# A fused image-and-text block with a selective scan: image tokens of one group in every step in place of two groups' in every second

### What does this kernel compute?

```python
patches = _patchify(x, 16)                                  # 64 x 36 x 768
proj = jnp.einsum('bnf,df->bnd', patches, W) + b
h = jnp.concatenate([cls, proj], axis=1) + pos_enc
h = jnp.concatenate([h, txt], axis=1)                       # 64 x 114 x 256
h = h + attn(layernorm(h))                                  # selective scan
h = h + ffn(layernorm(h))                                   # gated FFN, routed rows
...
# attn, in short:
xi, z = split(u @ W_in)
xc = silu(causal_conv(xi) + conv_b)
dt, Bm, Cm = split(xc @ W_x)
delta = softplus(dt @ W_dt + b_dt)
h_t = exp(delta_t * A) * h_(t-1) + delta_t * Bm_t * xc_t    # 512 channels x 16 states
y = sum_n(h_t * Cm_t) + xc * D
out = (y * silu(z)) @ W_out
```

### Which lines change?

The tokens of one group are made in each step, for group i+2 in step i, even or odd: 12 products of 72 columns instead of 144. VectorE adds the position terms for that one group. The patches of group i+3 are loaded in step i, once the tokens of group i+2 are made; ahead of the first step the patches of group 2 alone are loaded, no longer those of 3 too. The products that center the tokens wait for their own group's tokens alone, and no longer for the bank themselves, since the token products have waited for it in the same step.

```diff
@@ SyncE, before_first @@
                         sp.wait_ge(tok_mm, 2)
                         load_patches(2)
-                        load_patches(3)
                         sp.wait_ge(cent_mm, 2)
                         load_text(2)
@@ SyncE, body(i) @@
-
-                        if i == -2:
-                            sp.wait_ge(tok_mm, 1)
-                            load_patches(1)
-                        elif i % 2 == 1 and runs(i + 3):
+                        if runs(i + 3):
                             sp.wait_ge(tok_mm, i + 3)
                             load_patches(i + 3)
-                            load_patches(i + 4)
                         if runs(i + 1):
                             sp.wait_ge(dbl_ev, i + 2)
@@ TensorE @@
                     def center(g):
-                        if g >= 2 and g % 2 == 0:
-                            pe.wait_ge(img_done, g + 2)
-                        else:
-                            pe.wait_ge(img_done, g + 1)
-                            bank_c(g)
+                        pe.wait_ge(img_done, g + 1)
                         pe.wait_ge(txt_in, 16 * SEQ * (g + 1))
@@ TensorE, body(i), in unit k @@
-                            if k == 0 and i % 2 == 0 and runs(i + 2):
-                                tokens(i + 2, 2)
+                            if k == 0 and runs(i + 2):
+                                tokens(i + 2, 1)
@@ VectorE, body(i), in unit k @@
-                            if k == 3 and i % 2 == 0 and runs(i + 2):
+                            if k == 3 and runs(i + 2):
                                 image_tokens(i + 2)
-                                image_tokens(i + 3)
```

### Where does the old version spend its time?

The page is one execution under the profiler, slowest core; times in us unless marked ns, Lnnn a source line. Parts: engine busy times, 40 slices in busy tenths (PEclk is TensorE's granted clock), DMA queues, the critical chain, the costliest instruction groups (busy, mean ns, idle before and its releaser), DMA issues.

```text
span 1778.0 us, 27104 instructions
## 1 busy us (share of the span) xinstructions
PE 1475.8 (83%) x9464; PEld 1039.4 (58%) x9464; DVE 1582.9 (89%) x1387; ACT 1329.4 (75%) x3100; POOL 1569.1 (88%) x782
## 2 busy tenths in 40 slices
PE   7768888888887888888988888888888888887588
PEld 6545656555655656556666655666565656554355
DVE  2589999999999999999999999999999999999935
ACT  2577788787887888787777878878787888786644
POOL 1689999999999999999999999999998999998804
PEclk9888999998999999999998989999998999996899
DMA  3767755555666555656575555666655555656110
GB/s 112 149 129 190 155 128 114 122 120 131 136 131 141 127 125 116 127 121 146 120 152 122 119 114 125 136 135 132 141 128 117 117 126 127 137 117 137 35 34 15
DMA packets 194138, 217.94 MB, mean 123 GB/s; under 512 B 93979, under 2 KB 184485, under 8 KB 193490
## 3 DMA queue, kind: packets, MB, share of 16 engines
q1 hardware_dynamic: 193234, 215.04, 55.1%
q0 software_dynamic: 576, 1.17, 0.3%
q10 hardware_dynamic: 192, 0.01, 0.0%
HBM read 169.92 MB, written 46.62 MB: 122 GB/s over the span
## 4 chain that ended last, share of the span: by engine, by line
POOL 30%; DVE 30%; issue 15%; ACT 12%; PE 11%; DMA 2%; SPq 1%; DVEq 0%; ACTq 0%; POOLq 0%
POOL xr L1629 18%; DVE psum L1302 12%; DVE xr L1302 12%; POOL xr L1637 10%; ACT psum L1005 4%; DVE xr L1311 2%; PE psum L789 2%; DVE vv L1373 2%; PE psum L613 2%; PE psum L790 2%; ACT soft L1053 1%; ACT soft L1057 1%; PE psum L704 1%; ACT soft L1061 1%; ACT L1127 1%
## 5 line engine op out<-in xcount | busy, mean ns | idle before, releaser
L1629 POOL TENSOR_TENSOR xr<-u,bbc 128x912 f32<-128x912 f32 x512 | 1078.9, 2137 | 15.0 <-DMA u<-u_scratch 15.0
L1005 ACT ACTIVATE psum<-delta,a_neg 128x228 f32<-128x228 f32 x2048 | 805.6, 440 | 216.4 <-DVE xr L1311 184.8
L1302 DVE TENSOR_TENSOR_SCAN psum<-psum,xr 128x912 f32<-128x912 f32 x320 | 655.8, 2049 | 66.3 <-ACT psum L1005 54.6
L1637 POOL TENSOR_TENSOR xr<-xr,cbc 128x912 f32<-128x912 f32 x192 | 408.5, 2128 | 35.4 <-DVE xr L1302 32.5
L1302 DVE TENSOR_TENSOR_SCAN xr<-psum,xr 128x912 f32<-128x912 f32 x192 | 392.1, 2042 | 0.0
L718 PE MATMUL psum<-xr,fold 128*32 128x228 f32 x4096 | 299.2, 390 | 85.4 <-POOL xr L1637 59.0
L1311 DVE TENSOR_TENSOR xr<-psum,cbc 128x912 f32<-128x912 f32 x320 | 353.6, 1105 | 11.5 <-DVE psum L1302 0.5
L613 PE MATMUL psum<-xh,win 128*128 128x228 f32 x1024 | 227.6, 372 | 64.1 <-ACT xs L1036 33.5
L613 PEld LDWEIGHTS psum<-xh,win 128*128 128x128 f32 x1024 | 195.6, 196 | 95.8 <-ACT xs L1036 44.2
L718 PEld LDWEIGHTS psum<-xr,fold 128*32 128x32 f32 x4096 | 97.4, 113 | 222.3 <-issue 85.7
L668 PE MATMUL psum<-xi,conv_d 128*128 128x228 f32 x1024 | 210.9, 358 | 0.0
(11 more groups left out here) (201 smaller groups left out, 1656.3 us busy)
## 6 DMA issues: line engine op xcount, KB each, us to landing
delta<-delta_scratch SPq DMA_DIRECT2D x256, 228.0 KB, 6.4
u<-u_scratch SPq DMA_DIRECT2D x256, 228.0 KB, 4.2
bbc<-bc_scratch SPq DMA_DIRECT2D x128, 114.0 KB, 2.5
u_scratch<-u SPq DMA_DIRECT2D x64, 228.0 KB, 4.8
cbc<-bc_scratch SPq DMA_DIRECT2D x128, 114.0 KB, 2.7
delta_scratch<-delta SPq DMA_DIRECT2D x64, 226.0 KB, 5.6
out<-ob SPq DMA_DIRECT2D x32, 228.0 KB
h_scratch<-h SPq DMA_DIRECT2D x31, 228.0 KB
```

The costliest lines, as they stand in the source:

```text
L1005: ins = nc.scalar.activation(slot(k)[:, j * TOK:(j + 1) * TOK], delta4[:, c // 2, j, c % 2], ACT.Exp, scale=a_neg[:, c, j, n:n + 1])
L1302: nc.vector.tensor_tensor_scan(x if k in ON_POOL else slot(k), slot(k), x, 0.0, ALU.mult, ALU.add).then_inc(scan_done, 1)
L1629: nc.gpsimd.tensor_tensor(xr[:, k % XRING], u4[:, c // 2, :, c % 2], bbc[:, p, n].unsqueeze(1).to_broadcast([P, J, TOK]), ALU.mult).then_i ...
L1637: nc.gpsimd.tensor_tensor(xr[:, k % XRING], xr[:, k % XRING], cbc[:, p, k % NI].unsqueeze(1).to_broadcast([P, J, TOK]), ALU.mult).then_inc ...
```

### How long did it take before?

| what | value |
|---|---|
| time, median of 3 runs (lowest to highest) | 1781.32 us (1778.06 to 1785.29) |
| the profiled execution | 1780.39 us, span 1778.0 us |
| busy: VectorE / GpSimd / TensorE / ScalarE | 1582.9 / 1569.1 / 1475.8 / 1329.4 us |
| chain that ended last | GpSimd 30%, VectorE 30%, issue 15%, ScalarE 12%, TensorE 11% |
| mean granted clock of TensorE | 0.93 of full speed |
| granted clock from 841 to 852 us, in an odd step | 0.53 |
| granted clock from 892 to 901.5 us, in an even step | 1.00 |
| token matmuls (L628) | 57.7 us busy in all, 408 instructions |

### What was predicted before the run?

VectorE and GpSimd, sharing a step's 16 units, were taken as the bound; 8 to 11 us back from the long steps and 2 us in the first made about 11, 1781.3 to 1770 us, 8 times in 10 between 1760 and 1787.

### Faster or slower?

The kernel now needs 1.1% less time.

The kernel with one group's tokens in every step takes 1762.08 us (median of 4 runs, 1758.7 to 1765.2) against 1781.97 us before; the ratio is 0.9893, 95% interval 0.9873 to 0.9914. The profiled execution has a span of 1759.5 us, 18.5 us less than the 1778.0 of before.

The account below looks back on a forecast made before the run.

Parts of the forecast that it names:

- chain: Steps without tokens: TensorE's clock falls, the time-step projection takes 3.37 us in place of 1.77, softplus and bound engines wait.
- the share that comes back: Steps that get tokens now: half to two thirds of some 16 us lost comes back, 8 to 11 us.
- a thinner filling: 24 matmuls of 72 columns fill the same TensorE gap in every step, less densely; 8 to 11 us expected back.
- more gaps: In the step without tokens TensorE has more gaps and its granted clock falls to its lower level.
- The halved tokens: TensorE's 24 token matmuls of 72 columns in each step: 1.6 to 2.9 us, as the weight loads stay the same.
- The first step: TensorE waits 7.08 us there for two patch loads; with one to wait for, an estimated 2 us less.
- Transfers that only spread: Patch loads, one group in each step: they only spread, with no gain counted for them.
- The other side: Halved tokens no longer hold the clock: 15 steps at 50.19 lose 1 to 2 us each, about 1800 us; slower by over 0.5%: 0.17.

### Why was the prediction right, and where it was not?

The main cause, stated outright: in 10 of 14 odd steps of the kernel before, TensorE's granted clock fell to 0.50 (1.2 GHz) between about 18 and 22 us after the step's start. That is where the feed-forward output and the time-step projection run, and VectorE, which with GpSimd sets the length of a step, waits for what follows from them. Each such step took 51.11 to 52.56 us in place of 50.18. With tokens in every step the clock never falls in that stretch, steps 3 to 29 take 50.18 to 50.20 us, and the odd ones give back 16.1 us of the 18.5 between the two profiled spans.

- The forecast: 1770 us, within 1760 to 1787, faster by over 0.5%. Measured: 1762.08 us, inside the range, 2 us above its lower end. Direction and chain held: the long steps were odd ones, without tokens, and the time-step projection at half the clock made them long (3.37 us against 1.77). The forecast read the odd steps from one of 52.20 us, though; of the 14, four were as short as the even ones.
- Mis-sized was the share that comes back: half to two thirds of 16 us, 8 to 11, was forecast, and the odd steps gave back 16.1. The forecast took a thinner filling to give a part. It does not go by parts: with 24 useless matmuls of 72 columns (2.79 us) in the odd steps of the kernel before, and nothing else changed, it took 1763.78 us, ratio 0.9900; with 12 of them (1.45 us) it took 1784.58, ratio 1.0009. A step either has the fall between 18 and 22 us or has it elsewhere; with it a step lost 0.9 to 1.2 us when the clock came back after 3 to 4 us, and 2.0 to 2.4 when it stayed down for some 10.
- Half wrong was the mechanism behind it, that the tokens hold the clock up. They do not: before the change the clock fell in 13 of the 14 even steps too, though they had tokens, but there not between 18 and 22 us; after the change it still falls in 26 of 28 steps, in each later than 22 us, behind the projection's start, where it costs next to nothing. With a gap of about 2 us in place of the tokens, no work at all, the kernel took 1767.83 us, ratio 0.9916: in 12 of the 14 odd steps the fall then came in the gap or right behind it, 9 to 12 us after the step's start, ahead of the chain. In the two others the fall came between 18 and 22 us after all, and the same order of work took 52.41 and 52.58 us. So a later place for TensorE's work is not the cause by itself, and the clock's mean is no measure of it: that run's mean granted clock was 0.927, with 0.929 before and 0.946 after the change.
- What the tokens do change is the stretch ahead of that chain, from 14 to 18 us of a step. TensorE worked 1.0 of these 4 us in each of the ten long odd steps before, and 2.5 in every step from 3 to 29 after the change; with half the useless matmuls it still worked 1.3 to 1.6, and with the gap 3.2 to 4.0 in the 12 short odd steps and 2.0 in the two long ones. So the forecast's "more gaps" in the steps without tokens was right; where in the step they lay it left out.
- The halved tokens were estimated at 1.6 to 2.9 us, since the weight loads stay; they take 2.79, against 3.10 with twice the columns. The Trainium skill says in "TensorE: Matmul & The Clock Gate", section "Back-to-back issue gap", that in a stream of weight loads and matmuls the spacing is set by both. The trace agrees: with as many weight loads, a matmul of 72 columns takes 116 ns and one of 144 columns 129.
- The first step: an estimated 2 us for one patch load less to wait for. The wait fell from 7.08 to 4.95 us, the matmuls behind it took 5.39 us in place of 4.86, and at step 2 the kernel was 1.8 us ahead. That the shorter wait put it ahead is not shown: four other kernels kept both loads ahead of the first step, with waits of 6.67 to 7.22 us, and two of them came to step 2 about as early (at 162.1 us with the 24 useless matmuls and at 162.2 with the patches loaded one group a step; before the change at 163.8, after it at 162.0), two did not (164.1 with 12 useless matmuls, 163.7 with the gap). That this term came out may be luck.
- Transfers that only spread were taken to be worth nothing. With the patches loaded one group a step and nothing else changed, the kernel took 1779.18 us, ratio 0.9981 (0.9963 to 0.9998), with 11 of 14 odd steps still long.
- The other side, some 1800 us with both kinds of step long, did not come: no even step from 2 to 28 has the fall between 18 and 22 us, before or after. The step near the end that has no tokens in either kernel has the clock down there in both, and stayed long: 52.76 us before, 52.75 after.

Of the clock the Trainium skill says, in the same page, section "HAM oscillation — how this bites in real kernels", that idle time of TensorE between bursts makes its clock fall anew in every turn of a loop. The trace agrees in that the fall comes again and again (in 26 of 28 steps after the change), and the run with the gap bears on the idle time: with it the clock fell 9 to 12 us after the start of 12 of 14 odd steps, in the kernel before of 4.

Open stays why the fall comes where it does in a given step: with half the useless matmuls three of 14 odd steps had no fall between 18 and 22 us, with the gap two had it, and no run shows what sets them apart from the others. The step near the end without tokens shows the same: 52.76 us before the change, it took 51.15 with the 24 useless matmuls and 49.78 with the gap, although neither was put into that step. It was not tried whether the filling works at other places of the step.

### What carries over to other kernels?

When steps of a pipeline have different lengths, line up the steps by an instruction that runs once in each and read the granted clock in stretches of 2 us: it shows which fall of TensorE's clock lies on the critical chain and which is nearly free. Then read how long TensorE works in the few us ahead of that chain. What is worth changing is where TensorE's sparse stretch lies against that chain, and not the mean clock; useful work spread evenly over the steps, even at 90% of the cost for half the columns, did it here. The gain was not in proportion to the work moved: 24 useless matmuls in each odd step gave back all of these steps' loss, 12 gave back nothing.

### What did the runs show of the hardware that was not expected?

- TensorE's clock fell in nearly every step of all six kernels, although it was busy for 83 to 84% of the span in the kernel before and the one after; in steps 3 to 29 only the falls between 18 and 22 us of a step cost more than 0.2 us, 0.9 to 2.5 us each.
- Standing idle early (1.91 us) gave back 11.3 us in the odd steps, where useless work at that place gave 16.2: in 12 of 14 odd steps the clock fell 9 to 12 us after the step's start and was back at 1.00 by 16.4 us, before the chain needed it at 18.
- 24 float32 matmuls of 72 columns cost 2.79 us, 90% of the 3.10 us of 24 with 144 columns.
